# Rows of numbers in a PSUM bank for the comparisons of a graph network's edge loop

**Trace summary.** One profiled execution on the slowest core, in us unless ns is written; L12 is line 12 of the kernel. 1 busy time (PEld: TensorE's weight loads), 2 busy tenths in 40 slices (PEclk: granted clock), 3 DMA queues, 4 the chain that ended last, 5 costly groups with the idle time before them and its releaser, 6 DMA issues. The chain is left out here.

```text
span 1633.8 us, 28038 instructions
## 1 busy us (share of the span) xinstructions
PE 1238.2 (76%) x9028; PEld 997.1 (61%) x9119; DVE 1307.5 (80%) x2326; ACT 919.6 (56%) x2179; POOL 899.8 (55%) x845
## 2 busy tenths in 40 slices
PE   7878766988887689797888988898755660487776
PEld 5544445567765477675676777677544540487775
DVE  6698866487897678886788999898743799999995
ACT  1366564676777767687677877686501210444442
POOL 4077777777777777777777777777721000000000
PEclk9988887999999989898999999999977755799997
DMA  6233332488765768856887788778645600665541
GB/s 215 63 90 89 110 84 75 110 234 215 209 183 183 215 180 249 226 161 184 249 220 201 199 242 225 220 203 262 182 125 154 176 0 0 238 224 190 181 159 40
DMA packets 246341, 276.29 MB, mean 169 GB/s; under 512 B 35107, under 2 KB 194114, under 8 KB 242855
## 3 DMA queue, kind: packets, MB, share of 16 engines
q1 hardware_dynamic: 196802, 183.59, 38.1%
q10 hardware_dynamic: 23524, 37.35, 10.5%
q0 software_dynamic: 25856, 53.42, 9.9%
HBM read 163.07 MB, written 111.20 MB: 168 GB/s over the span
## 5 line engine op out<-in xcount | busy, mean ns | idle before, releaser
L1792 POOL DMA_INDIRECT edge_rows<-x_rows,pos x808 | 872.0, 1079 | 294.5 <-issue 227.2
L1169 PEld LDWEIGHTS ps_d<-back_one,back 128*128 128x128 f32 x2070 | 269.6, 205 | 84.0 <-issue 47.2
L1169 PE MATMUL ps_d<-back_one,back 128*128 128x128 f32 x2070 | 275.9, 290 | 31.5 <-DVE back_one L1473 31.5
L1332 ACT ACTIVATE h_edge<-ps_wh,w_col 128x128 f32<-128x128 f32 x808 | 229.7, 367 | 102.3 <-PE ps_wh L1125 100.9
L1445 DVE TENSOR_TENSOR x_rows<-ps_wh,h_edge 128x512 f32<-128x512 f32 x202 | 138.6, 686 | 175.1 <-DMA edge_rows<-x_rows,pos 110.8
L968 PE MATMUL ps_wh<-yard 128*128 128x150 bf16 x1575 | 141.9, 237 | 127.7 <-DVE yard L958 95.9
L1132 PE MATMUL ps_wh<-wf,filt 128*128 128x128 f32 x1616 | 235.9, 291 | 0.5 <-DVE filt L1441 0.5
L1118 PE MATMUL ps_v<-f_t,wf 128*128 128x512 f32 x404 | 230.6, 655 | 5.8 <-issue 5.8
L968 PEld LDWEIGHTS ps_wh<-yard 128*128 128x128 bf16 x1575 | 111.9, 101 | 175.5 <-DVE yard L958 128.9
L1132 PEld LDWEIGHTS ps_wh<-wf,filt 128*128 128x128 f32 x1616 | 207.0, 201 | 2.5 <-DVE filt L1441 2.5
L2362 PE MATMUL ps_wh<-loan,wgt 128*126 128x129 f32 x1250 | 153.6, 286 | 50.8 <-DVE wgt L2316 50.7
(11 more groups left out here) (308 smaller groups left out, 1515.8 us busy)
## 6 DMA issues: line engine op xcount, KB each, us to landing
c_tab<-yard SPq DMA_DIRECT2D x25, 1575.0 KB
c_in<-c_tab SPq DMA_DIRECT2D x25, 1575.0 KB, 6.6
dst_bc<-dst ACTq DMA_DIRECT2D x99, 252.0 KB
back<-edge_rows SPq DMA_DIRECT2D x42, 516.0 KB
edge_rows<-x_rows,pos POOLq DMA_INDIRECT x808
back<-edge_rows SPq DMA_DIRECT2D x50, 258.0 KB
back<-edge_rows SPq DMA_DIRECT2D x55, 193.5 KB
m_tab<-yard SPq DMA_DIRECT2D x25, 393.8 KB
```

The lines of the kernel that those rows point to most:

```text
L1169: mm = nc.tensor.matmul(acc(m, c), back[:, n % BR, k0 + t, 0:D], back_one[:, m % 2, o + t, :], start=t == 0, stop=t == k1 - k0 - 1, skip_g ...
L1332: copy = nc.scalar.activation(h_edge[:, j, q, :], ps_wh[:, bank, 1, q * D:(q + 1) * D], ACT.Copy, scale=w_col[:, t(q)])
L1792: return pool.indirect_dma_start(table[s], bass.IndirectOffsetOnAxis(places_here, 0), rows, None)
```

**Timings so far.**

| | us |
|---|---|
| time, median of 3 runs | 1639.59 (1639.51 to 1644.81) |
| the profiled execution: its own time | 1635.67 |
| the profiled execution: span | 1633.8 |
| busy: TensorE | 1238.2 (76%) |
| busy: VectorE | 1307.5 (80%) |
| busy: ScalarE | 919.6 (56%) |
| busy: GpSimd | 899.8 (55%) |

**Computes.**

```python
# layer 0: h = x @ W_in + b_in
Wij = ssp(f_ij @ Wf1 + bf1) @ Wf2 + bf2        # per edge, ssp = softplus - log 2
x_ij = h[idx_j] * (Wij * rcut_ij[:, None])     # idx_j = dst
agg = segment_sum(x_ij, idx_i, n_atoms)        # idx_i = src, in no order
out = ssp(agg @ Wo1 + bo1) @ Wo2 + bo2
# layer 1: attention over the same edges
e = leaky_relu(h_att[src] @ a1 + h_att[dst] @ a2, 0.2); e = e - max(e)
alpha = exp(e) / (segment_sum(exp(e), dst)[dst] + 1e-9)
h_neigh = segment_sum(h_msg[src] * alpha, dst)
```

**Change tried.** One bank of `ps_d` (bank 1) now holds three rows of numbers, written once at half 49 by VectorE: 0 to 127 in f32, and the two bf16 rows of the dense counts, copied as f32 words that hold two bf16 numbers each. The read-back masks and the one-hots of the counts compare with these rows instead of with rows in SBUF; the other operand and the output stay in SBUF. The read-back sums, which alternated between the two banks of `ps_d`, all go to bank 0, so that TensorE's sums of a set wait until the set before is added to `agg_t`; this addition now stands ahead of the half's product in VectorE's order instead of behind it. The loops for several windows or rounds keep the rows in SBUF.

```diff
@@ -262 @@
-        iota_lo = plot([P, P], BF16, 2)
-        iota_key = plot([P, KW], BF16, 2)
+        iota_two = plot([P, (P + KW) // 2])
+        iota_lo = iota_two.bitcast(BF16)[:, 0:P]
+        iota_key = iota_two.bitcast(BF16)[:, P:P + KW]
@@ -869 @@
-            def acc(m, first, count=1):
-                return ps_d[:, m % 2, first * P:(first + count) * P]
+            def acc(first, count=1):
+                return ps_d[:, 0, first * P:(first + count) * P]
+
+            iota_ps = ps_d[:, 1, 0:P]
+            iota_pairs = ps_d[:, 1, P:P + (P + KW) // 2]
+            iota_lo_ps = iota_pairs.bitcast(BF16)[:, 0:P]
+            iota_key_ps = iota_pairs.bitcast(BF16)[:, P:P + KW]
@@ -947 @@
-            def one_hots(buf, pair):
+            def one_hots(buf, pair, lo_numbers, key_numbers):
...
-                    iota_lo[:, :].rearrange("p (n u) -> p n u", u=2).unsqueeze(1).to_broadcast([P, GP, P // 2, 2]),
+                    lo_numbers.rearrange("p (n u) -> p n u", u=2).unsqueeze(1).to_broadcast([P, GP, P // 2, 2]),
...
-                    iota_key[:, :].rearrange("p (n u) -> p n u", u=2).unsqueeze(1).to_broadcast([P, GP, KW // 2, 2]),
+                    key_numbers.rearrange("p (n u) -> p n u", u=2).unsqueeze(1).to_broadcast([P, GP, KW // 2, 2]),
@@ -1162 @@ sums (TensorE)
                     pe.wait_ge(back_made, m + 1)
-                    if m >= 2:
-                        pe.wait_ge(back_out, m - 1)
+                    need(pe, back_out, m)
...
-                            mm = nc.tensor.matmul(acc(m, c), back[:, n % BR, k0 + t, 0:D], back_one[:, m % 2, o + t, :],
+                            mm = nc.tensor.matmul(acc(c), back[:, n % BR, k0 + t, 0:D], back_one[:, m % 2, o + t, :],
@@ -1469 @@
-                def compare(out, lo, count):
+                def compare(out, lo, count, numbers):
                     return nc.vector.tensor_tensor(out, lo.unsqueeze(2).to_broadcast([P, count, P]),
-                                                   iota_f[:].unsqueeze(1).to_broadcast([P, count, P]), ALU.is_equal)
+                                                   numbers.unsqueeze(1).to_broadcast([P, count, P]), ALU.is_equal)
+
+                def numbers_to_psum():
+
+                    dve.wait_ge(keyed, len(BANKS))
+                    dve.wait_ge(lo_sb, len(BANKS))
+                    nc.vector.tensor_copy(iota_pairs, iota_two)
+                    nc.vector.tensor_copy(iota_ps, iota_f[:]).then_inc(cs, 1)
+                    dve.wait_ge(cs, CS_PASSES + 1)
@@ -1488 @@ back_ones (VectorE)
-                        ones = compare(back_one[:, m % 2, o:o + k1 - k0, :], back_lo[:, n % 4, k0:k1], k1 - k0)
+                        ones = compare(back_one[:, m % 2, o:o + k1 - k0, :], back_lo[:, n % 4, k0:k1], k1 - k0,
+                                       iota_ps)
@@ -1627 @@ into (VectorE)
-                        ins = nc.vector.tensor_tensor(o, acc(m, c0, c1 - c0), o, ALU.add)
+                        ins = nc.vector.tensor_tensor(o, acc(c0, c1 - c0), o, ALU.add)
@@ -1657 @@ one_window (VectorE)
                         if k < NH:
+                            if k - 2 in SET_AT:
+                                into(SET_AT[k - 2])
                             products(k)
+                        elif k - 2 in SET_AT:
+                            into(SET_AT[k - 2])
                         for n in ranked_at(k):
                             rank_part(n)
                         if k == 4:
                             rest_of_tables()
-                        if k - 2 in SET_AT:
-                            into(SET_AT[k - 2])
+                        if k == C_FROM - 1:
+                            numbers_to_psum()
                         if k in SET_AT:
                             back_ones(SET_AT[k])
...
                         for g in groups_at(k + 1):
-                            count_group(g)
+                            count_group(g, iota_lo_ps, iota_key_ps)
```

More of the change, by code:

```diff
@@ L1275, in whole_round @@
                             for k in range(KS[s]):
-                                mm = nc.tensor.matmul(acc(0, 0), back[:, 0, k, 0:D], wide_one[:, k, :], start=k == 0,
+                                mm = nc.tensor.matmul(acc(0), back[:, 0, k, 0:D], wide_one[:, k, :], start=k == 0,
                                                       stop=k == KS[s] - 1)
@@ L1603, in pair_part, with count_group @@
                     keys(b).then_inc(keyed, 1)
-                def count_group(g):
+                def count_group(g, lo_numbers, key_numbers):
                     if g == 0:
@@ L1610, in count_group @@
                         dve.wait_ge(c_mm, g - OR + 1)
-                    one_hots(g % OR, slice(g * GP, (g + 1) * GP)).then_inc(oh_done, 1)
+                    one_hots(g % OR, slice(g * GP, (g + 1) * GP), lo_numbers, key_numbers).then_inc(oh_done, 1)
                 def count_all():
@@ L1618, in count_all @@
                     for g in range(NGR):
-                        count_group(g)
+                        count_group(g, iota_lo, iota_key)
                 def into(m):
@@ L1715, in whole_round @@
                             dve.wait_ge(m_off, n + w + (s * NB + 1))
-                            compare(wide_one[:, 0:KS[s], :], back_lo[:, 0, 0:KS[s]], KS[s]).then_inc(m_one, 1)
+                            compare(wide_one[:, 0:KS[s], :], back_lo[:, 0, 0:KS[s]], KS[s],
+                                    iota_f[:]).then_inc(m_one, 1)
                             dve.wait_ge(m_mm, n + w + (s * NB + 1))
                             o = agg_t[:, bass.ds(w * P, P)]
-                            nc.vector.tensor_tensor(o, acc(0, 0), o, ALU.add).then_inc(m_out, 1)
+                            nc.vector.tensor_tensor(o, acc(0), o, ALU.add).then_inc(m_out, 1)
                 def past(s, cols, k):
@@ L1778, in _ @@
                                 n = at * TGR + (g + 1 - NB * TGR)
-                                one_hots(0, t * TP + g * GP).then_inc(l_oh, 1)
+                                one_hots(0, t * TP + g * GP, iota_lo, iota_key).then_inc(l_oh, 1)
                                 dve.wait_ge(l_mm, n)
```

**After the run.** Faster: a run takes 4.4% less time than it did.

The kernel takes 1565.58 us (median of 4 runs, 1563.77 to 1567.41) where the one before took 1639.55 us over the runs taken beside it: a ratio of 0.9555, with a 95% interval of 0.9527 to 0.9583.

What follows compares the result with a forecast made beforehand. The prediction took GpSimd's scatters to set the pace over most of the edge loop. Its terms, 50 - 15 - 3 = 32 us less, gave 1607 us, range 1578 to 1648 us.

Steps and rivals of the forecast that it cites:

- GpSimd sets the pace: Over most of the edge loop: GpSimd paces the kernel, busy 573 of 730 us, with some 12 us waiting for other engines.
- two-operand comparisons hold it: Edge loop: VectorE's operations on two SBUF operands hold GpSimd's scatters, making up most of a 68 us excess.
- The size of the hold: Edge loop scatters: excess of 0.13 us x 520 = 68 us, of which some 50 us were expected to go.
- The reserve of a quarter for other causes: Edge loop scatters: only about three quarters of the 68 us excess, some 50 us, were expected to go.
- The 15 us taken off for the ring of landing scatters: Before VectorE's products: landing scatters become the next limit, with 83 us of waits, so 15 us of gain is lost.
- The 3 us for the last read-back sets: Last read-back sets: TensorE and VectorE now alternate in one bank, adding 3 us.
- the early addition of the sums to `agg_t`: Edge loop: moving the sums early falls into VectorE's waits and costs nothing.
- The strongest rival: Loop comparisons: bf16 falls to f32 rate with a PSUM operand, adding 228 us VectorE work, about 1750 us; slower given 0.13.

**Why the prediction fell short.**

The main cause of the measured 74 us: in the kernel before, VectorE's comparisons of two SBUF operands lengthened GpSimd's scatters, which set the pace of the edge loop, by 81 us in all; with one operand in PSUM the scatters keep to the 0.97 us of an undisturbed one. The mean scatter of the loop, from 340 us on, fell from 1100 to 968 ns. With the change kept but the rows of numbers back in SBUF, the mean was 1109 ns and the kernel took 1649.09 us.

- That GpSimd sets the pace and that two-operand comparisons hold it: right. The loop's last scatter starts 77 us earlier. With only the masks in PSUM the kernel took 1618.44 us, with only the one-hots 1601.53 us. The section "Two Vector instructions with no wait between them" of the Trainium skill's page "VectorE: DVE Perf Modes" says that the second SBUF read interface, through which an operation with two SBUF inputs takes one of them, is shared with GpSimd; the traces agree, with 0.18 to 0.21 us of longer scatters, on average, for each microsecond of such operations, in f32 and in packed bf16 alike.
- The size of the hold was the first term that failed. It was taken as 68 us, over the 730 us from 460 us on, and three quarters of that, 50 us, were expected to go. But read-back and counts begin near 330 us, so the excess was 611 x (1100 - 968) ns = 81 us, and all of it went. The reserve of a quarter for other causes had no row behind it.
- The 15 us taken off for the ring of landing scatters, in which a half's product waits until the scatters of the half four before have landed, was the second. VectorE's 83 us of such waits were read as a limit that would come next. They were GpSimd's own slowness passed on: faster scatters cut them from 73.4 to 28.5 us in the stretch from 460 to 1110 us, and with a ring of five halves instead of four the kernel before took 1641.37 us against 1638.65 us, the changed one 1570.18 us against 1565.58 us. GpSimd's waits for others grew by 4 us, not 15.
- The 3 us for the last read-back sets, which share one PSUM bank since the other holds the rows of numbers, were too few: the read-back behind the last scatter grew from 43 to 49 us. With a second bank there it took 44.6 us in the profile, though the time of the kernel, 1565.91 us, showed no gain.
- That the early addition of the sums to `agg_t`, ahead of the half's product, costs nothing was right, but what it is there for was missed: it keeps down what the single bank costs. With the addition back behind the product, in one bank, the kernel took 1581.62 us, 16 us more, since TensorE's sums then wait for it (35.5 instead of 9.0 us) and the next product comes late.
- The strongest rival, that with an operand in PSUM the bf16 comparisons fall to the pace of f32, didn't come about: they took 747 and 851 ns (751 and 856 before). Its price was near: with f32 rows in PSUM the same comparisons took 1345 and 1552 ns and the kernel 1740.91 us, where about 1750 had been put (228 us of work less 108 us of idle time, over 1640 us, gives 1760). The tier table of the Trainium skill's page "VectorE: DVE Perf Modes" (section "The perf-mode tier table") gives tensor_tensor with any PSUM operand the single rate; for the bf16 comparisons here that holds only with an f32 row, and the measurement decides.

So the terms come out as -81 for the scatters and +4 for GpSimd's waits (together -77), +6 for the read-back and +1 for the second layer, against the forecast of -50, +15 and +3.

**What to carry to other kernels.**

Where GpSimd sets the pace, look at the spread of its instruction times: a floor of 0.97 us under a mean of 1.10 us was here time that another engine took from it, and VectorE operations with two SBUF operands are the first to suspect. An operand that stays constant can live in PSUM without slowing VectorE's comparisons, if bf16 rows are packed as pairs; the bank that it takes has a price of its own (here 6 us of read-back, and 16 us more had the addition not moved). Sum such an excess over the whole stretch in which the cause runs, not over a window chosen by eye. A wait upstream of the engine that sets the pace is no limit of its own until a deeper buffer changes the time.

**What was not expected.**

VectorE can be held too. In the changed kernel its one-source comparison of 512 bf16 numbers, 0.41 us as a rule, is sometimes longer; timeline from 400 us on, VectorE:

```profile
401.53 0.47 DVE L1441 TENSOR_SCALAR onehot_t<-dst_bc,base_p,win_off 126x512 bf16<-126x512 int16 x1
...
416.69 0.60 DVE L1441 TENSOR_SCALAR onehot_t<-dst_bc,base_p,win_off 126x512 bf16<-126x512 int16 x1
...
425.71 0.48 DVE L1441 TENSOR_SCALAR onehot_t<-dst_bc,base_p,win_off 126x512 bf16<-126x512 int16 x1
```

and GpSimd:

```profile
400.94 0.96 POOL L1811 DMA_INDIRECT edge_rows<-x_rows,pos  x1 [0.30 <-issue]
...
416.23 0.97 POOL L1811 DMA_INDIRECT edge_rows<-x_rows,pos  x1 [0.30 <-issue]
...
425.13 0.97 POOL L1811 DMA_INDIRECT edge_rows<-x_rows,pos  x1 [0.31 <-issue]
```

Each long one (0.47, 0.60 and 0.48 us) began beside a scatter and ended 0.09 to 0.10 us behind it (402.00 and 401.90, 417.29 and 417.20, 426.19 and 426.10 us). Of 157 such comparisons from 300 us on, 27 took longer than 0.45 us, and 6 of 157 in the kernel before; with only the one-hots' rows in PSUM it was 20 of 158, with only the masks' row 5 of 157. The mean from 460 us on rose from 411 to 432 ns. What this comparison shares with the scatter wasn't tried. And the hold on GpSimd was nearly the same for masks and one-hots, a fifth of their time, though the packed one-hots work through twice as many numbers in it.
